# A deferred subtraction on GpSimd and earlier loads of the last stage's operands, in a mixture layer

### What is the reference?

```
# x: (8, 512, 256) tokens after layernorm, 64 experts with 32 slots each (2048 slots)
logits = (einsum('tzd,ed->tze', x, phi_w) + phi_b).reshape(t, z, n, p)
D = softmax(logits, axis=3)          # over the 32 slots of an expert
C = softmax(logits, axis=2)          # over the 64 experts
X = clip(einsum('tznp,tzd->npd', D, x), -33000, 65000)
X = tanh(layernorm(X))
Y = einsum('npd,ndH->npH', X, expert_w) + expert_b
return einsum('tznp,npH->tzH', C, Y)
```

### Which lines change?

In dispatch GpSimd issues the subtraction of unit n-1 behind the multiplication of unit n. LAG and the number of f16 buffers (DISP) go from 3 to 4. Behind the last store of logits, SyncE waits until the last unit's logits are made, then loads the first four blocks of weights into the memory of xlnT (the left operand of the logits), and, behind the completion of all stores, the first logits block into the memory of phi (the right operand). The last stage uses xlnT's memory for its second buffer of exponentials and for the weights, and phi's and xtok's memory for the ring of logits; it loads the bias, logits block 1, and the weights from block 4 on, with logits block 2 behind weights block 4.

```diff
 D_SCALE = 2.0 ** 14
 TOP = 2.0 ** 14
+W_RING = 4
 TERMS = tuple((i, j, c) for i, j in ((0, 0), (0, 1), (1, 0)) for c in range(DC))
 class Kept:
     pass
+def load_expert(eng, ahead, ew, b):
+    for j in range(4):
+        eng.dma_start(ahead.w[:, b % W_RING, j, :, :], ew[4 * b + j].rearrange("(c p) h -> p c h", p=P)
+                      ).then_inc(ahead.w_loaded[b % W_RING], 16)
 @contextmanager
...
-def dispatch(nc, m, ps, tag, xtok, xlnT, phi, xacc, mct, logits_kept, stored):
+def dispatch(nc, m, ps, tag, xtok, xlnT, phi, xacc, mct, logits_kept, stored, ahead, ew):
...
     UN = UNIT // PS
     HALF_EB = EB // 2
     UNITS_D = 2 * T
-    LAG, EX, DISP = 3, 4, 3
+    LAG, EX, DISP = 4, 4, 4
     KEPT = len(stored)
     CHUNK = 8
     CUT_AFTER = {T + CHUNK * j + CHUNK - 1: j for j in range(T // CHUNK)}
...
                 half, t = half_of(n)
                 sp.wait_ge(l_copied, n + 1)
                 sp.dma_start(logits_kept[t // KB, half, :, t % KB, :], kept[:, n % KEPT, :]).then_inc(stored[n % KEPT], 16)
+            sp.wait_ge(l_ready, UNITS_D)
+            for b in range(W_RING):
+                load_expert(sp, ahead, ew, b)
             for i, s in enumerate(stored):
                 sp.wait_ge(s, 16 * len(range(i, UNITS_D, KEPT)))
+            sp.dma_start(ahead.lg[0], logits_kept[0, 0]).then_inc(ahead.l_loaded[0], 16)
         @block.tensor
         def _(pe):
...
                     pool.wait_ge(c_chain, 3 * j + 3)
                     pool.tensor_tensor(parts[:, :, 2, :], mrest[:, :, :], parts[:, :, 1, :], ALU.subtract).then_inc(c_cut, 1)
+            def low(n):
+                pool.wait_ge(high, n + 1)
+                pool.tensor_tensor(disp[:, n % DISP, 1, :], ex[:, n % EX, :], disp[:, n % DISP, 0, :],
+                                   ALU.subtract).then_inc(d_ready, 1)
             for n in range(UNITS_D):
                 pool.wait_ge(r_scaled, n + 1)
                 d = ex[:, n % EX, :].rearrange("p (n q) -> p n q", q=PS)
                 pool.tensor_tensor(d, d, rds[:, n % 2, :].unsqueeze(2).broadcast_to([P, UN, PS]), ALU.mult).then_inc(d_made, 1)
-                pool.wait_ge(high, n + 1)
-                pool.tensor_tensor(disp[:, n % DISP, 1, :], ex[:, n % EX, :], disp[:, n % DISP, 0, :],
-                                   ALU.subtract).then_inc(d_ready, 1)
+                if n:
+                    low(n - 1)
                 for j, piece in PIECE_AFTER[n]:
                     cut_piece(j, piece)
+            low(UNITS_D - 1)
         @block.vector
         def _(dve):
...
             sums(UNITS_D - 1)
-def experts_and_combine(nc, m, ps, tag, logits_kept, mct, yt, ew, eb_in, out):
-    W_RING = 4
+def experts_and_combine(nc, m, ps, tag, logits_kept, mct, yt, ahead, ew, eb_in, out):
     AHEAD = 10
     EARLY = 6
...
     UNIT = SLOTS // 2
     L_RING = 3
     with phase_of(nc, tag) as (ctx, sem, sb):
-        ct = [m.area[:, :, :].rearrange("p t d -> p (t d)").rearrange("p (b n) -> p b n", b=EB), sb("ct1", [P, EB, BANK])]
-        ctp = [t[:, :, :].bitcast(F16) for t in ct]
+        ct = [m.area[:, :, :].rearrange("p t d -> p (t d)").rearrange("p (b n) -> p b n", b=EB), ahead.ct]
+        ctp = [t.bitcast(F16) for t in ct]
         norm = sb("norm", [P, NT, BANK])
         csum = sb("csum", [P, BANK])
-        lg = sb("lg", [P, L_RING, KB, UNIT])
+        lg, w, w_loaded, l_loaded = ahead.lg, ahead.w, ahead.w_loaded, ahead.l_loaded
         rsum = sb("rsum", [P, 2, BANK])
         yp = sb("yp", [P, 2, EB, D], F16)
-        w = ct[1][:, :, :].rearrange("p (r j c) n -> p r j (c n)", r=W_RING, j=4).rearrange("p r j (c d) -> p r j c d", c=DC)
         xT = yp[:, :, :, :].rearrange("p i e d -> p (i e d)").bitcast(F32).rearrange("p (c s) -> p c s", c=DC)
         stats, mv = sb("stats", [P, EB, 6]), sb("mv", [P, EB, 2])
         ve, sdv, rs = sb("ve", [P, EB]), sb("sdv", [P, EB]), sb("rs", [P, EB])
...
         scale, back = sb("scale", [P, 1]), sb("back", [P, 1])
         LT, SUM, Y = 0, 3, 4
-        w_loaded = [sem(f"w_loaded{i}") for i in range(W_RING)]
         b_loaded = sem("b_loaded")
         clipped, stats_done, mv_done, ve_done = sem("clipped"), sem("stats_done"), sem("mv_done"), sem("ve_done")
         sd_done, rs_done, x_normed, tanh_done = sem("sd_done"), sem("rs_done"), sem("x_normed"), sem("tanh_done")
...
         e_topped, y_chain, gathered = sem("e_topped"), sem("y_chain"), sem("gathered")
         y_high, y_low = sem("y_high"), sem("y_low")
         lt_ready = sem("lt_ready")
-        l_loaded = [sem(f"l_loaded{i}") for i in range(L_RING)]
         ct_exp = sem("ct_exp")
         added = sem("added")
         sum_ready = sem("sum_ready")
...
                 wait(pe, ct_exp, n - LT_RING + 1)
                 bank = lt_bank(n)
                 for zt in range(KB):
-                    pe.matmul(bank[:, zt * P:(zt + 1) * P], lg[:, load % L_RING, zt, at:at + P], m.ident[:, :],
+                    pe.matmul(bank[:, zt * P:(zt + 1) * P], lg[load % L_RING][:, zt, at:at + P], m.ident[:, :],
                               start=(zt == 0), stop=False, is_transpose=True)
                 pe.matmul(bank, m.sameneg[0:3 * PS, :], mct[0:3 * PS, g * BANK:(g + 1) * BANK],
                           start=False, stop=True).then_inc(lt_ready, 1)
...
             def load_logits(n):
                 wait(sp, lt_ready, EB // 2 * (n - L_RING + 1))
-                sp.dma_start(lg[:, n % L_RING, :, :], logits_kept[n // 2, n % 2]).then_inc(l_loaded[n % L_RING], 16)
+                sp.dma_start(lg[n % L_RING], logits_kept[n // 2, n % 2]).then_inc(l_loaded[n % L_RING], 16)
             def store(g):
                 o = out.rearrange("a (t p) d -> p (a t) d", p=P)
                 sp.wait_ge(x_added, 2 * g)
                 sp.dma_start(o[:, 4 * (g - 1):4 * g, :], m.x[:, 4 * (g - 1):4 * g, :]).then_inc(stored, 16)
-            load_logits(0)
             sp.dma_start(bias[:, :], eb_in).then_inc(b_loaded, 16)
-            for b in range(EB):
-                if b in (2, 3):
-                    load_logits(b - 1)
+            load_logits(1)
+            for b in range(W_RING, EB):
                 wait(sp, e_ready, b - W_RING + 1)
-                for j in range(4):
-                    sp.dma_start(w[:, b % W_RING, j, :, :], ew[4 * b + j].rearrange("(c p) h -> p c h", p=P)).then_inc(w_loaded[b % W_RING], 16)
+                load_expert(sp, ahead, ew, b)
+                if b == W_RING:
+                    load_logits(2)
             for n in range(L_RING, 2 * G):
                 load_logits(n)
                 if out is not None and n % 2 == 1 and n >= 5:
...
                 sb2 = lambda n, shape, dt=F32: c2.enter_context(nc.sbuf_tensor(f"{tag}_{n}", shape, dt))
                 xacc, mct = sb2("xacc", [P, EB, D]), sb2("mct", [3 * PS, N], BF16)
                 logits_stored = [nc.alloc_semaphore(f"{tag}_logits_stored{i}") for i in range(3)]
-                with ExitStack() as inner:
-                    sb3 = lambda n, shape, dt=F32: inner.enter_context(nc.sbuf_tensor(f"{tag}_{n}", shape, dt))
-                    xlnT, phi = sb3("xlnT", [P, 2, DC, N], F16), sb3("phi", [P, 2, DC, SLOTS], F16)
-                    xtok = sb3("xtok", [P, T, 2, D], F16)
-                    loads = [(phi[:, part, :, :], phi_parts[part]) for part in range(2)]
-                    loads += [(xlnT[P - 1:P, :, DC - 1, :], x_rows)]
-                    project_out_and_norm(nc, m, ps, f"{tag}_in", m.area, wo, bias, xacc[:, 0:DC, :], xlnT, xtok, loads, early.phi_stored)
-                    dispatch(nc, m, ps, f"{tag}_disp", xtok, xlnT, phi, xacc, mct, logits_kept, logits_stored)
-                experts_and_combine(nc, m, ps, f"{tag}_mix", logits_kept, mct, xacc, t["expert_w"], t["expert_b"], out if last else None)
+                ahead = Kept()
+                ahead.w_loaded = [nc.alloc_semaphore(f"{tag}_w_loaded{i}") for i in range(W_RING)]
+                ahead.l_loaded = [nc.alloc_semaphore(f"{tag}_l_loaded{i}") for i in range(3)]
+                xlnT, phi = sb2("xlnT", [P, 2, DC, N], F16), sb2("phi", [P, 2, DC, SLOTS], F16)
+                xtok = sb2("xtok", [P, T, 2, D], F16)
+                ahead.ct = xlnT[:, :, :, :].rearrange("p a c n -> p (a c n)").bitcast(F32).rearrange("p (b n) -> p b n", b=EB)
+                ahead.w = ahead.ct.rearrange("p (r j c) n -> p r j (c n)", r=W_RING, j=4).rearrange("p r j (c d) -> p r j c d", c=DC)
+                ahead.lg = [phi[:, :, :, :].rearrange("p a c n -> p (a c n)").bitcast(F32).rearrange("p (k n) -> p k n", k=KB)]
+                both = xtok[:, :, :, :].rearrange("p t a d -> p (t a d)").bitcast(F32).rearrange("p (i k n) -> p i k n", i=2, k=KB)
+                ahead.lg += [both[:, i, :, :] for i in range(2)]
+                loads = [(phi[:, part, :, :], phi_parts[part]) for part in range(2)]
+                loads += [(xlnT[P - 1:P, :, DC - 1, :], x_rows)]
```

(3 more changed lines are left out.)

### What did one profiled run look like?

The page is one execution under the profiler, slowest core; times in us unless marked ns, Lnnn a source line. Parts: engine busy times, 40 slices in busy tenths (PEclk is TensorE's granted clock), DMA queues, the critical chain, the costliest instruction groups (busy, mean ns, idle before and its releaser), DMA issues. The chain is left out here.

```text
span 4621.1 us, 95006 instructions
## 1 busy us (share of the span) xinstructions
PE 4212.9 (91%) x39150; PEld 1875.0 (41%) x39150; DVE 4020.9 (87%) x5551; ACT 3224.8 (70%) x6007; POOL 863.2 (19%) x966
## 2 busy tenths in 40 slices
PE   7699999999999799969997999999999997998799
PEld 4222222322222466638762222223222225655487
DVE  5799999999987788859958999999999867987699
ACT  3377898888999455535544789988889994555354
POOL 2100001100001476710001000011000013766000
PEclk9799999999999899989997999999999998999899
DMA  7100000000000122273141000000000001222632
GB/s 176 68 16 8 2 15 16 9 15 9 2 2 2 36 94 90 92 260 125 59 119 35 22 2 2 15 16 9 15 9 2 2 2 53 96 87 91 242 143 77
DMA packets 96665, 246.75 MB, mean 53 GB/s; under 512 B 14820, under 2 KB 59188, under 8 KB 87860
## 3 DMA queue, kind: packets, MB, share of 16 engines
q1 hardware_dynamic: 91464, 234.10, 13.8%
q0 software_dynamic: 4768, 6.59, 1.2%
HBM read 140.81 MB, written 98.58 MB: 52 GB/s over the span
## 5 line engine op out<-in xcount | busy, mean ns | idle before, releaser
L851 ACT ACTIVATE a_att_pt<-ps 128x512 f32<-128x512 f32 (+3 forms) x2304 | 1145.3, 561 | 207.8 <-PE ps L783 179.0
L851 ACT ACTIVATE b_att_pt<-ps 128x512 f32<-128x512 f32 (+3 forms) x2304 | 1144.8, 561 | 207.1 <-PE ps L783 178.9
L906 DVE TENSOR_REDUCE a_att_mx<-ps 128x2 f32<-128x1024 f32 (+3 forms) x1040 | 1145.5, 1163 | 84.0 <-PE ps L747 71.1
L906 DVE TENSOR_REDUCE b_att_mx<-ps 128x2 f32<-128x1024 f32 (+3 forms) x1040 | 1145.7, 1164 | 82.1 <-PE ps L747 70.3
L802 PE MATMUL ps<-a_att_pt,a_v 128*17 128x256 f32 (+1 forms) x8704 | 671.3, 380 | 10.6 <-ACT a_att_osb L838 9.7
L802 PE MATMUL ps<-b_att_pt,b_v 128*17 128x256 f32 (+1 forms) x8704 | 670.4, 380 | 10.6 <-ACT b_att_osb L838 9.7
L783 PE MATMUL ps<-a_q,a_k 51*128 51x512 f16 (+3 forms) x1152 | 362.4, 369 | 0.2 <-ACT a_att_pt L851 0.2
L783 PE MATMUL ps<-b_q,b_k 51*128 51x512 f16 (+3 forms) x1152 | 360.9, 368 | 0.2 <-ACT b_att_pt L851 0.2
L747 PE MATMUL ps<-a_k,a_q 48*128 48x512 f16 (+3 forms) x1152 | 294.2, 379 | 49.9 <-DVE a_att_mx L906 41.1
L747 PE MATMUL ps<-b_k,b_q 48*128 48x512 f16 (+3 forms) x1152 | 294.3, 379 | 47.2 <-DVE b_att_mx L906 38.9
L783 PE MATMUL ps<-b_att_q,b_att_k 51*128 51x512 f16 (+3 forms) x1152 | 331.8, 365 | 1.3 <-ACT b_att_pt L851 0.8
(11 more groups left out here) (330 smaller groups left out, 6736.5 us busy)
## 6 DMA issues: line engine op xcount, KB each, us to landing
logits_kept<-f_disp_kept SPq DMA_DIRECT2D x64, 512.0 KB, 2.6
f_mix_lg<-logits_kept SPq DMA_DIRECT2D x16, 2048.0 KB, 7.9
logits_kept<-g_disp_kept SPq DMA_DIRECT2D x64, 512.0 KB, 2.6
g_mix_lg<-logits_kept SPq DMA_DIRECT2D x16, 2048.0 KB, 11.6
f_mix_ct<-in_expert_w SPq DMA_DIRECT2D x64, 256.0 KB, 6.4
g_mix_ct<-in_expert_w SPq DMA_DIRECT2D x64, 256.0 KB
a_parts_q<-a_qkv_cut SPq DMA_DIRECT2D x24, 256.0 KB
a_parts_k<-a_qkv_cut SPq DMA_DIRECT2D x24, 256.0 KB
```

What stands on the lines that cost most here:

```text
L851: act.activation(pt[:, s % PT_RING, i, 0:width], ps[:, at:at + width], ACT.Exp, scale=unscale).then_inc(pt_ready, 1)
L906: dve.tensor_reduce(mx[u % 2][:, h:h + 2, t, c], both, AX.X, ALU.max).then_inc(ring_read, 1)
```

### How long did it take before?

| | |
|---|---|
| runs, us | 4622.64, 4622.35, 4621.08 (median 4622.35) |
| profiled execution, us | 4622.8 |
| its span, us | 4621.1 |
| granted TensorE clock, mean | 0.97 of full speed |
| TensorE matmul busy | 4212.9 us, 91% |
| VectorE busy | 4020.9 us, 87% |
| ScalarE busy | 3224.8 us, 70% |
| GpSimd busy | 863.2 us, 19% |
| DMA | 246.75 MB, mean 53 GB/s |

### What did the forecast say?

TensorE's pace in dispatch, 5.50 us per unit against a floor of 5.24, was taken as the bound. Per layer 13 less 2.7 plus 2.5, about 13; two layers, 26 us, so 4596 us, range 4578 to 4611.

### Did it help?

Change in run time: -0.57%.

The changed kernel takes 4591.58 us (median of five runs, 4587.45 to 4601.76), the kernel before 4621.08 us in five runs; the ratio is 0.9943, 95% interval 0.9931 to 0.9955, so 26 us less by the ratio (21 to 32). The forecast was 4596 us.

The account below looks back on a forecast made before the run.

Parts of the forecast that it names:

- The pace: Dispatch on TensorE: 5.50 us per unit falls to a floor of 5.24; 0.26 us times some 58 units, 15 us per layer.
- The cut for the loop: Dispatch: the cast, copy, exponential, scaling, multiplication loop is itself close to 5.24 us, so 13 us per layer counted, not 15.
- The subtraction lands 4 us later: Dispatch on GpSimd: the subtraction lands about 4 us later in the unit's life, against 5.24 us of new lag; wait should go.
- The tail: End of dispatch: the last subtraction stands behind four pieces of the last cut, 0.67 us each; about 2.7 us per layer lost.
- The last stage: Little gain expected despite 9.97 us of waiting for first logits and later waits for weights; 2.5 us per layer counted.
- the earlier first logits: Last stage: an earlier first transposition frees ScalarE sooner and may give 2 to 3 us.
- the refill of the four weight buffers: Last stage: buffers full until near 2007 us, then fourteen times 3.0, 42 us, to 2049, where block 15 starts today.

### Why was the prediction right, and where its steps missed?

The kernel became 26 us faster by the ratio, inside the range of 4578 to 4611 us, and for the main reason given: TensorE waits less in dispatch, and in the steady part of its first half not at all. From the first to the last logits it took 365.3 and 365.1 us in the two mixture layers, f and g, before and 348.2 and 346.0 after, 17.1 and 19.1 us less. The dispatch part of the change alone, with all loads where they had been, took 4595.23 us against 4621.34 (ratio 0.9948); the loads alone took 4621.59 us (ratio 1.0004). That is the main cause, shown from both sides. That the total was met to the microsecond is in part luck: the forecast added up to 13 us per layer, and the profiles of the two kernels show 15.4 and 17.1.

**The pace: right in mechanism, too small in size.** The prediction took 0.26 us for some 58 units, 15 us, and counted 13, since the loop of ScalarE and GpSimd (cast, copy, exponential, scaling, multiplication) looked close to TensorE's pace. The floor is 5.21 us per unit and not 5.24, and 63 steps lie between the first and the last logits: 0.29 times 63 is 18 us, between the 17.1 and 19.1 measured. The cut for the loop was wrong: in 120 us of the first half TensorE was busy for 120.00.

**Why a wait of 0.65 us came up in every third unit.** Before, TensorE made the products of a unit three units behind its logits. A unit's logits, its VectorE and ScalarE work, its multiplication, cast and subtraction, its products, and then the logits four units later form one cycle; these must fit into four periods, and VectorE's order takes one of them (a unit is summed behind the next unit's subtraction of the maxima). The kernel before shows the other three, from one unit's logits over VectorE's work on them and the sum, multiplication, cast and subtraction of the unit before, to the logits three units later:

```profile
1752.03 2.75 PE L1139 MATMUL ps<-f_phi,f_xlnT 128*128 128x512 f16 x12
1754.82 1.23 DVE L1251 TENSOR_REDUCE f_disp_md<-ps 128x32 f32<-128x1024 f32 x1 [1.04 <-PE ps L1139]
...
1758.22 1.21 DVE L1240 TENSOR_REDUCE f_disp_sd<-area 128x32 f32<-128x1024 f32 x1
...
1760.59 1.91 POOL L1229 TENSOR_TENSOR area<-area,f_disp_rds 128x1024 f32<-128x1024 f32 x1 [0.78 <-ACT f_disp_rds L1187]
...
1762.59 1.05 ACT L1190 CAST area<-area 128x1024 f16<-128x1024 f32 x1 [2.08 <-POOL area L1229]
...
1763.71 2.13 POOL L1231 TENSOR_TENSOR area<-area 128x1024 f16<-128x1024 f32 x1 [1.21 <-ACT area L1190]
...
1768.53 2.75 PE L1139 MATMUL ps<-f_phi,f_xlnT 128*128 128x512 f16 x12
```

The products start at 1765.90, 0.06 us behind the end of the subtraction. From logits to logits it is 16.50 us, and each step starts when the one ahead of it, or the work ahead of it on its engine, ends, so in this order three units do not take less. One more unit of lag gives that cycle a fourth period, so TensorE's own 5.21 us bind. The Trainium skill's "Perfetto Trace Analysis", section "Optimization Strategy", says that the same gap repeating on the engine that should be saturated can mean too few buffers for the next tile. Here the gap repeated, but no buffer was waited for: the cast into its f16 buffer, at 1762.59, waited for the multiplication, and the last products to read that buffer had started at 1749.39. A fourth f16 buffer and one unit more of lag, together and alone, took 120 us of the first half from 115.28 to 120.00 us busy; no run raised the one without the other.

**The subtraction lands 4 us later: right, and it is not free.** It ended 5.25 us after the start of its unit's multiplication before (1760.59 to 1765.84) and 9.22 us after (1737.66 to 1746.88), 3.97 us later. Deferred without the extra lag, it made the kernel much slower, 4959.86 us: two periods were left for 15.3 us, and each pair of units waited 4.65 us. With the lag it pays in the second half alone: with the lag and the old order the logits took 353.8 and 354.3 us and the kernel 4603.06. There GpSimd's four short pieces, which cut the column maxima, delay a chain of multiplication, cast and subtraction that has no slack, and TensorE waits 3.2 us behind each transposition of the pieces; with the deferral GpSimd no longer stands idle for 1.21 us between a unit's multiplication and subtraction, has 1.2 us of slack ahead of the next multiplication, and these waits are 1.9 us. The prediction had not split the gain between lag and order: by the ratios the lag alone gave 17 us (0.9964) and lag and order together 24 (0.9948), with intervals that overlap.

**The tail: right in size, by a reading that was wrong.** The prediction counted four pieces of 0.67 us, 2.7 us per layer, from a row of four times 0.67 us. That row is one of the four pieces, once for each of the four chunks. The four pieces of the last cut are two of 0.67 us and two of 0.40 and took 2.3 us. The subtraction of the unit before, 2.1 us, now stands ahead of the last one as well, and the 1.2 us of waiting for its cast are gone: 2.3 and 2.1 less 1.2 is 3.2, of which 0.3 came back because the last multiplication stood earlier. The stretch from the last logits to the last transposition grew from 19.7 us to 22.5 and 22.6, close to the 2.7 by luck.

**The last stage: right in sum, by two steps that missed.** The prediction gave 2 to 3 us for the earlier first logits, with no row behind that size, and nothing for the rest. From the last transposition to the first expert it fell by 6.7 us per layer, from 24.3 to 17.6. VectorE's statistics had long been ready and waited for ScalarE's square root, which stood behind the exponentials of the first logits. The kernel before, and then the changed one (VectorE's reciprocal, with the idle time ahead of it):

```profile
1998.68 0.26 DVE L1494 RECIPROCAL f_mix_rs<-f_mix_sdv 128x16 f32<-128x16 f32 x1 [7.63 <-ACT f_mix_sdv L1448]
```

```profile
1974.97 0.25 DVE L1508 RECIPROCAL f_mix_rs<-f_mix_sdv 128x16 f32<-128x16 f32 x1 [0.93 <-ACT f_mix_sdv L1462]
```

That wait shrank by 6.70 us in layer f and 6.68 in layer g (7.69 to 1.01), the whole of it: the step that failed is the size of this term, 2.5 us where 6.7 were won. And the refill of the four weight buffers, which the prediction put at no loss, cost 3.0 and 3.7 us in the experts and came with 1.3 and 0.9 behind them. So 6.7 less 4.3 to 4.6 leaves 2.1 to 2.4 us, beside a forecast of 2.5: two misses that cancel, which is luck.

**Where that gain went: into the DMA queue.** It was idle in the changed kernel from 1975 to 1985 us (busy share 0.05), because four weight blocks of 1 MB, out of 16, filled their ring, and it had 14 MB left when expert block 0 set the first buffer free, as forecast. What the forecast took as given was that a 2 MB block of stored logits stands among them, right ahead of weights block 5. With that one load moved into the idle stretch the experts took 45.2 and 45.5 us instead of 50.3 and 51.0, and the kernel 4575.69 us (ratio 0.9899). The Trainium skill's "DMA: Bandwidth & Descriptors", section "Queues, rings and completion order", says that each DMA engine takes descriptors in ring order; the trace agrees, in that weights block 5, issued behind the 2 MB, was waited for 3.59 us in layer f, and not at all once they stood elsewhere.

The forecast had no term for the combination, which took 1.2 us more in both layers. The lower granted clock behind the wait ahead of its last 192 products accounts for it (0.69 over the first 5 us in layer f, against 1.00 before). With dispatch or the loads alone it showed in one layer and not in the other. Why the clock falls behind one such wait and not behind an equal one stays open.

### What carries over to other kernels?

When a saturated engine shows the same short wait every few units, write the cycle down as a sum of durations that must fit into a number of periods: it says whether one more unit of lag or a shorter chain pays, and what reordering costs without the lag. Work moved later in a software pipeline moves its last piece behind whatever stands there, so look at the tail. Loads brought forward into a ring can be given back, as most of the 6.7 us were here, if the queue then stands idle: see what stands first when the ring opens, and put independent loads into the idle stretch.

### What did the runs show of the hardware?

A wait on TensorE costs more than its length where the granted clock falls behind it. With the subtraction deferred and no extra lag, the stretch with the end of a wait of 4.65 us and the products behind it had a mean granted clock of 0.66 of full speed, so most of it at the lower of the two levels (1.2 GHz of 2.4); in the next 7 us it was 1.00:

```profile
1701.00:1706.00 5.00, 4.51 (x25) 3.31 (x26) 0.84 (x2) 2.61 (x4) 3.79 (x3) 0.66 0.26 105
1706.00:1713.00 7.00, 7.00 (x46) 4.37 (x45) 4.42 (x4) 0.90 (x1) 0.64 (x1) 1.00 0.01 2
```

The same 24 matmuls took 4.46 us there and 2.78 us afterwards. That is 1.68 us on top of a wait of 4.65, and over some 31 pairs in each of two layers an estimated 104 us; the run took 60 to 120 us more than was expected of it.

The length of the wait did not decide it alone. Ahead of the last 192 products of the combination, in layer f, TensorE waited 2.54 us in the kernel before and 2.53 us in the changed one. The granted clock over the next 5 us was 1.00 in the one and 0.69 in the other, where the first 2.5 us ran at 0.50, the lower level; the products took 21.37 and 22.64 us.
